# Two quarters of each attention batch weighed by GpSimd, and ScalarE copying transposed rows, in a two-layer graph network

## The chip, the cores and the metric

One core of a Trainium2 chip. A core has five engines with a queue each: TensorE (PE in the profile), VectorE (DVE), ScalarE (ACT), GpSimd (POOL) and SyncE (SP), which only issues transfers here. Engines meet through semaphores. The metric is device time in microseconds; lower is better. The kernel before takes 3026.36 us, the median of 3 runs (3024.7 to 3030.7).

## The reference

Two layers over a graph of 3125 nodes with 256 features each. The part that the change touches is cut out here: the graph attention of the first layer (8 heads of 32), its sum with the skip path, and the gating rows of the last block, from which scores for 4 experts come.

```python
q, k, v = (x @ Wq + bq), (x @ Wk + bk), (x @ Wv + bv)        # 8 heads of 32
alpha = jnp.einsum('ehc,ehc->eh', q[dst], k[src]) / jnp.sqrt(jnp.float32(C))
amax = jax.ops.segment_max(alpha, dst, num_segments=n)
ex = jnp.exp(alpha - amax[dst])
attn = ex / jax.ops.segment_sum(ex, dst, num_segments=n)[dst]
out = jax.ops.segment_sum(v[src] * attn[:, :, None], dst, num_segments=n)
out = out + x @ Ws + bs                                      # skip path
...
h = (x_flat @ W_gat).reshape(M, HEADS, NUM_EXPERTS)          # 4 heads x 4 experts
a_src = (h * att_src).sum(-1)
a_dst = (h * att_dst).sum(-1)
```

## The kernel before

Nodes lie in 25 blocks of 128 (`NB`), one node a partition; `k.X` holds them all. Edges, sorted by the node they end in, are cut into 440 steps of 128 edges (`T1`), one edge a partition. Every stage is a block of five programs, one for each engine, whose order is written out by hand; nothing is reordered.

**attention** (lines 899 to 1260) goes through the steps in 28 batches of 16 (`B16`), each of four quarters of 4 steps (`Q4`). GpSimd gathers the key and value rows of each step into a ring of 32 steps (`at_kv`; line 949), and waits before each until TensorE has summed the step that had the place (`summed`) and VectorE has multiplied to within 12 steps (`multiplied`). TensorE fetches query rows with one-hot matrices (`fetch`, line 1041); VectorE multiplies them with the keys (`multiply`, 1138), sums over each head (`reduce`, 1147), finds the running maximum over edges of a node with scans (1231 to 1249) and subtracts it (`at_below`, 1255), once a batch. ScalarE takes the exponential of the four quarters into the last 8 columns of `at_kv` (1014, `exped`). Then the value rows are weighed by it: quarters 0, 1 and 3 by VectorE in one instruction of 128x1024 each (`weight`, 1156, `weighted`), quarter 2 by ScalarE in 32 small ones (1003, `weighed`). TensorE sums weighed rows into nodes with one-hot matrices (`attend`, 1066) and VectorE adds them to the accumulator (`add`, 1167), two steps at a time. Weighing and adding of batch j go beside the scores of batch j + 1, in the turn that follows `at_below` of batch j.

In that turn VectorE's order is: multiply, `hot_n` (the one-hot matrix for a later fetch), `rescale` of the accumulator, weight quarter 0, reduce, weight quarter 1, add 0, reduce, add 1, add 2, multiply, add 3, multiply, weight quarter 3, add 4, reduce, add 5, two multiplies, reduce, add 6, add 7, the scans. TensorE's is: two fetches, attend 0, a fetch, attend 1 to 3, a fetch, attend 4 and 5, and so on; attend 2 and 3 take quarter 1, 6 and 7 quarter 3.

**combine0** (1263 to 1350) makes, block by block, node + attention / denominator + skip path. ScalarE normalises (`c_xn`, line 595 in a helper), GpSimd adds the bias to `X` (1289), TensorE transposes the normalised rows into PSUM (1297), VectorE copies them to SBUF (`keep`, 1329), TensorE multiplies (1307), VectorE divides, adds and adds (1339, 1341, 1343) and takes statistics (475).

**gate_rows** (2568 to 2668) normalises and transposes the same way (`gr_xn`, 2611), copies the transposed rows twice, once for its own matmul and once into `xnT` for the experts that follow (`keep`, 2639, 2640), multiplies by 16 weight columns (2621), and VectorE forms the two attention terms of each row from the 16 results (2651 to 2656). SP writes the rows to a table in memory (2599) and loads expert weights between.

Of the kernel before, what the change touches and what calls it, by code (L numbers as in the profile page):

```python
# [31 lines left out]
H1 = 8  # L32
# [854 lines left out]
def attention(nc, k, e, q_parts, kv_tab, acc):  # L887
# [9 lines left out]
    with Scope(nc) as s:  # L897
# [35 lines left out]
        weighed = s.sem("at_weighed")  # L933
# [7 lines left out]
        with nc.Block(no_gpsimd_drain=True) as block:  # L941
            @block.gpsimd
            def _(pool):
                for t in range(T1):
                    if t >= RING * Q4:
                        pool.wait_ge(summed, t - RING * Q4 + 1)
                    if t >= AHEAD + 2:
# [3 lines left out]
                        in_offset=bass.IndirectOffsetOnAxis(ap=e.src[:, t:t + 1], axis=0)).then_inc(got[t // Q4 % RING], 16)  # L951

# [70 lines left out]
            def _(pe):  # L1023
# [21 lines left out]
                def attend(j, *xs):  # L1045
                    for x in xs:
# [58 lines left out]
            def _(dve):  # L1105
# [87 lines left out]
                for j in range(batches + 1):  # L1193
# [8 lines left out]
                    weight(A, 1)  # L1202
# [11 lines left out]
                    weight(A, 3)  # L1214
# [48 lines left out]
def combine0(nc, k, acc, stats):  # L1263

    with Scope(nc) as s:
# [9 lines left out]
        with nc.Block(no_gpsimd_drain=True) as block:  # L1275
            @block.scalar
            def _(act):
                for i in range(0, NB // B5):
                    for j in range(B5):
                        act.wait_ge(turned, i * B5 + j + 1)  # L1280
                        normed_block(nc, k, act, i * B5 + j, xn[:, j, :], normed)
# [10 lines left out]
            def _(pe):  # L1292
# [7 lines left out]
                def turn(i, last=False):  # L1300
                    for j in range(B5):
# [3 lines left out]
                        pe.wait_ge(kept, b + 3)  # L1305
                        for c in range(KC):
# [11 lines left out]
            def _(dve):  # L1318
# [3 lines left out]
                dve.sem_inc(kept, 2)  # L1322
# [4 lines left out]
                def keep(b, j):  # L1327
                    dve.wait_ge(turned, b + B5 + 1)
                    v.tensor_copy(xT[:, j], ps_t[j % 2][:, 0:D].rearrange("p (c t) -> p c t", t=P)).then_inc(kept, 1)

                def turn(i, last=False):
                    c = Chain(dve, chain, i * (3 * B5) + 2)
                    for j in range(B5):
# [3 lines left out]
                        if not (last and j == B5 - 1):  # L1337
                            keep(b + 1, (j + 1) % B5)
# [7 lines left out]
                keep(0, 0)  # L1346
                for i in range(0, NB // B5 - 1):
                    turn(i)
                turn(NB // B5 - 1, last=True)
# [1220 lines left out]
def gate_rows(nc, k, h_tab, d_parts, xnT, row_cols, x1):  # L2570


    with Scope(nc) as s:
        xn = s.sb("gr_xn", [P, B5, D])
        xT = s.sb("gr_xT", [P, B5, KC, P])
        h = s.sb("gr_h", [P, B5, GW + H2])
        as_dst = s.sb("gr_as_dst", [P, NB, H2])
        pr = s.sb("gr_pr", [P, 2, 16])
# [3 lines left out]
        normed, turned, kept, done, ready, chain, spread = (  # L2582
            s.sem("gr_" + q) for q in ("normed", "turned", "kept", "done", "ready", "chain", "spread"))
        out = [s.sem(f"gr_out{j}") for j in range(B5)]
        PER = 4
        with nc.Block(no_gpsimd_drain=True) as block:
            @block.scalar
            def _(act):
                for i in range(0, NB // B5):
                    for j in range(B5):  # L2590
                        act.wait_ge(turned, i * B5 + j + 1)
                        normed_block(nc, k, act, i * B5 + j, xn[:, j, :], normed)

            @block.sync
            def _(sp):
                for i in range(0, NB // B5):
                    for j in range(B5):
                        sp.wait_ge(ready, i * B5 + j + 1)
                        sp.dma_start(h_tab[ds((i * B5 + j) * P, P), :], h[:, j, 0:GW]).then_inc(out[j], 16)
# [5 lines left out]
            def _(pe):  # L2605
                nc.tensor.matmul(ps_c[:, :], k.ones[0:1, :], k.gat_rows[:, :], start=True, stop=True).then_inc(spread, 1)
                def turned_block(b, j):
                    pe.wait_ge(normed, b + 1)
                    pe.wait_ge(kept, 2 * b + (4 if j == 0 else 2))
                    for c in range(KC):  # L2610
                        ins = nc.tensor.transpose(ps_t[j % 2][:, c * P:(c + 1) * P], xn[:, j, c * P:(c + 1) * P], k.ident[:, :])
                    ins.then_inc(turned, 1)

                def turn(i, last=False):
                    for j in range(B5):
                        b = i * B5 + j
                        if not (last and j == B5 - 1):
                            turned_block(b + 1, (j + 1) % B5)
                        pe.wait_ge(kept, 2 * b + 5)
# [738 lines left out]
```

## Time and profile before

| | us |
|---|---|
| median of 3 runs | 3026.36 |
| runs, lowest and highest | 3024.7, 3030.7 |
| the profiled execution | 3023.47 |
| its span, first to last instruction | 3021.7 |
| busy in the span: PE / DVE / ACT / POOL | 2281.1 / 2035.0 / 1375.9 / 1641.5 |
| attention stage | from 283.5 to about 1002 |
| combine0 | from about 1003 to 1062 |
| gate_rows | from about 2372 to 2419 |

A busy share is a mean over stages with different limits, so a stage is read by its own windows. In a row of a group of instructions stand line, engine, operation, result <- inputs, shapes and count, then busy time and mean ns of one, then the engine's idle time in front of them and what ended it. In a timeline row stand start, duration, engine, line, and in brackets the idle time before it with its releaser. Instructions of one engine may overlap by some tens of nanoseconds.

### The profile page before, as it was taken

To read this page: it belongs to the slowest core of one execution; us is meant where nothing else is said; L and a number is where in the kernel's file an instruction comes from. 1 tells how busy PE (TensorE), PEld (TensorE's weight loads), DVE (VectorE), ACT (ScalarE), POOL (GpSimd) and SP (SyncE) were. 2 spreads that over 40 slices of the span, in tenths; PEclk is the share of its full clock that TensorE was granted. 3 is DMA by queue.
4 is the path that set the end of the run, shared out by engine and by line. 5 is a ranking of instruction groups with operands and counts; after the bars stand their busy time and mean duration, and the time that the engine had idled before them with its cause. 6 is when DMAs were issued, how large, how long until landed. Compare 5 with 4: busy or idle time off the path is not lost. (4 is left out here: it accounts for less than half of the span.)

```text
span 3021.7 us, 41600 instructions
## 1 busy us (share of the span) xinstructions
PE 2281.1 (75%) x11076; PEld 1512.9 (50%) x11076; DVE 2035.0 (67%) x4208; ACT 1375.9 (46%) x4369; POOL 1641.5 (54%) x1754
## 2 busy tenths in 40 slices
PE   3997777777777656699965578777778788888785
PEld 2554455555555455556623223222337677777664
DVE  4564899999999888701075699999984722222586
ACT  0221566666666244321242588888972122222232
POOL 1544766666664204567776677777752077777200
PEclk8998788888888855599976799999989689989898
DMA  3212766666664022233232233333321211111004
GB/s 105 54 41 80 217 192 197 195 193 193 195 193 140 1 58 73 58 88 94 87 85 62 82 105 105 103 104 105 105 63 16 61 37 36 32 37 37 17 1 182
DMA packets 165629, 289.12 MB, mean 96 GB/s; under 512 B 55933, under 2 KB 99970, under 8 KB 165407
## 3 DMA queue, kind: packets, MB, share of 16 engines
q0 software_dynamic: 79344, 187.14, 22.8%
q1 hardware_dynamic: 73906, 80.60, 8.6%
q10 hardware_dynamic: 12156, 18.72, 1.7%
q8 instruction: 102, 1.67, 0.2%
q14 instruction: 121, 0.98, 0.1%
HBM read 250.08 MB, written 36.25 MB: 95 GB/s over the span
## 5 line engine op out<-in xcount | busy, mean ns | idle before, releaser
L949 POOL DMA_INDIRECT at_kv<-kv_tab,e_src x440 | 431.9, 981 | 265.5 <-PE at_a L1066 152.4
L2358 PE MATMUL cv_ps<-cv_msg,cv_hot 128*128 128x512 f32 x880 | 431.1, 632 | 145.3 <-DVE acc L2413 126.5
L2345 POOL DMA_INDIRECT cv_x<-x_tab,e_src x440 | 423.7, 963 | 147.7 <-issue 98.8
L2794 POOL DMA_INDIRECT gs_h<-h_tab,fc_q x312 | 295.1, 946 | 184.9 <-issue 93.6
L2358 PEld LDWEIGHTS cv_ps<-cv_msg,cv_hot 128*128 128x128 f32 x880 | 162.0, 198 | 414.1 <-ACT cv_msg L2371 252.6
L2009 POOL DMA_INDIRECT pairs<-gating_pair,gating_place x281 | 275.9, 982 | 149.0 <-issue 66.5
L2371 ACT ACTIVATE cv_msg<-cv_x,factors 128x64 f32<-128x64 f32 x1320 | 356.5, 333 | 0.0
L2413 DVE TENSOR_TENSOR acc<-acc,cv_ps 128x256 f32 x880 | 306.9, 412 | 6.5 <-PE cv_ps L2358 3.8
L2369 ACT ACTIVATE cv_msg<-cv_x,factors 128x256 f32<-128x256 f32 x440 | 217.8, 495 | 122.6 <-DMA cv_x<-x_tab,e_src 122.6
L1066 PE MATMUL at_a<-at_kv,at_hot_e 128*128 128x264 f32 x880 | 252.9, 416 | 13.9 <-ACT at_hot_e L993 9.9
L1041 PE MATMUL at_q<-q_parts,at_hot_n 128*128 x1320 | 228.2, 329 | 42.5 <-DVE at_hot_n L1128 21.1
L2751 ACT ACTIVATE gs_x_hid<-gs_x_h,x_b 128x128 f32<-128x128 f32 x320 | 91.5, 369 | 303.9 <-PE gs_x_h L2718 303.9
L2728 PE MATMUL gs_x_y<-x_w,gs_x_hid 128*128 128x256 f32 x640 | 171.6, 419 | 51.6 <-DVE gs_y L2758 51.5
L1041 PEld LDWEIGHTS at_q<-q_parts,at_hot_n 128*128 128x128 bf16 x1320 | 147.3, 113 | 112.7 <-issue 61.2
L1066 PEld LDWEIGHTS at_a<-at_kv,at_hot_e 128*128 128x128 f32 x880 | 163.7, 207 | 47.3 <-ACT at_hot_e L993 19.0
L1003 ACT ACTIVATE at_kv<-at_kv 128x32 f32<-128x32 f32 x864 | 185.6, 306 | 0.0
L1167 DVE TENSOR_TENSOR acc<-acc,at_a 128x528 f32 x220 | 154.0, 700 | 39.5 <-PE at_a L1066 31.9
L2871 DVE TENSOR_REDUCE gs_as_dst<-gs_d 128x32 f32<-128x96 f32 x39 | 10.1, 258 | 250.7 <-DMA gs_h<-h_tab,fc_q 250.7
L2728 PEld LDWEIGHTS gs_x_y<-x_w,gs_x_hid 128*128 128x128 f32 x640 | 128.7, 210 | 73.7 <-issue 46.9
L2718 PE MATMUL gs_x_h<-xnT,x_w 128*128 128x128 f32 x1280 | 161.0, 283 | 0.0
L2718 PEld LDWEIGHTS gs_x_h<-xnT,x_w 128*128 128x128 f32 x1280 | 157.9, 199 | 2.7
L1138 DVE TENSOR_TENSOR at_kv<-at_kv,at_q 128x512 f32<-128x512 f32 x220 | 147.2, 680 | 15.9 <-DVE at_ends L1240 6.1
(546 smaller groups left out, 4437.9 us busy)
## 6 DMA issues: line engine op xcount, KB each, us to landing
x_space<-in_L_ffn_w SPq DMA_DIRECT2D x16, 1024.0 KB, 7.0
at_rel_row<-e_rel_rows SPq DMA_DIRECT2D x55, 256.0 KB, 4.5
experts_out<-gs_y ACTq DMA_DIRECT2D x20, 512.0 KB, 2.7
x_y<-experts_out SPq DMA_DIRECT2D x20, 512.0 KB, 6.9
at_kv<-kv_tab,e_src POOLq DMA_INDIRECT x440, 3.7
cv_x<-x_tab,e_src POOLq DMA_INDIRECT x440, 2.8
kv_tab<-p_qkv SPq DMA_DIRECT2D x25, 256.0 KB, 2.0
gs_h<-h_tab,fc_q POOLq DMA_INDIRECT x312, 2.4
```

The lines of the kernel that those rows point to most:

```text
L949: nc.gpsimd.indirect_dma_start(out=kv[:, t % (RING * Q4), 0:2 * D], out_offset=None, in_=kv_tab, in_offset=bass.IndirectOffsetOnAxis(ap=e. ...
L1041: ins = nc.tensor.matmul(ps_q[dd % 3][:, u, :], hot_n[:, t // Q4 % NHOT, t % Q4 * P:(t % Q4 + 1) * P], q_parts[:, ds(b, 1), n, :].rearrang ...
L1066: nc.tensor.matmul(to, hot_e[:, t // Q4 % NEDGE, t % Q4, :], kv[:, t % (RING * Q4), D:2 * D + H1], start=(u == 0), stop=(u == 1), skip_gro ...
L2009: nc.gpsimd.indirect_dma_start(out=pairs, out_offset=bass.IndirectOffsetOnAxis(ap=place_i[:, c:c + 1], axis=0), in_=pair[:, c, :], in_offs ...
L2345: nc.gpsimd.indirect_dma_start(out=xg[:, i % RT, u, :], out_offset=None, in_=x_tab, in_offset=bass.IndirectOffsetOnAxis(ap=e.src[:, t:t + ...
L2358: nc.tensor.matmul(ps[u % R][:, :], hot[:, i % 2, u, :], msg[:, i % 2, u, :], start=True, stop=True).then_inc(summed, 1)
L2369: nc.scalar.activation(msg[:, h, u, 0:D], xg[:, i % RT, u, :], ACT.Copy, scale=factor[:, t:t + 1, 0])
L2371: ins = nc.scalar.activation(msg[:, h, u, D + m * M:D + (m + 1) * M], xg[:, i % RT, u, 0:M], ACT.Copy, scale=factor[:, t:t + 1, 1 + m])
L2413: v.tensor_tensor(row, row, ps[u % R][:, n * D:(n + 1) * D], ALU.add).then_inc(added, 1)
L2718: ins = self.nc.tensor.matmul(self.ps_h[e % 2][:, f * P:(f + 1) * P], self.x1.w1[:, e, c, f * P:(f + 1) * P], self.xnT[:, c, b * P:(b + 1) ...
L2728: ins = self.nc.tensor.matmul(self.ps_y[e % 2][:, 0:D], self.hid[:, e % 2, f, :], self.x1.w2[:, e, f, :], start=(f == 0), stop=(f == FX // ...
L2794: nc.gpsimd.indirect_dma_start(out=hg[:, i % RT, u, :], out_offset=None, in_=h_tab, in_offset=bass.IndirectOffsetOnAxis(ap=e.src[:, i * U ...
```

## The change

Three edits. In attention, GpSimd weighs quarters 1 and 3 of each batch in one `tensor_tensor` each, in place of VectorE; these stand in GpSimd's queue among the gathers, in front of the gathers of steps 0 and 4 of the batch two further on. TensorE waits for them on a semaphore of their own. In combine0, ScalarE copies the transposed rows from PSUM to SBUF in place of VectorE, each copy behind the normalisation of the next block; TensorE and ScalarE wait explicitly for ring places that VectorE's order protected before. In gate_rows, ScalarE makes one copy straight into `xnT`, which the matmul then reads; the attention terms come from the matmul itself, with 8 more weight columns that VectorE multiplies once beforehand (24 columns in place of 16); VectorE then only copies 20 and 4 columns a block out of PSUM.

```diff
 # attention, GpSimd
+                def weigh(j, x):
+                    hh = 4 * j + x
+                    if hh >= halves:
+                        return
+                    pool.wait_ge(exped, hh + 1)
+                    rows = kv[:, slot(hh), D:2 * D].rearrange("p u (h d) -> p u h d", d=HD)
+                    nc.gpsimd.tensor_tensor(rows, rows, wide(kv[:, slot(hh), 2 * D:2 * D + H1].unsqueeze(3), [P, Q4, H1, HD]),
+                                            ALU.mult).then_inc(pooled, 1)
                 for t in range(T1):
+                    if t >= 2 * B16 and t % B16 in (0, 4):
+                        weigh(t // B16 - 2, 1 + t % B16 // 2)
                     if t >= RING * Q4:
                         pool.wait_ge(summed, t - RING * Q4 + 1)
...
+                for j in range((T1 - 1) // B16 - 1, batches):
+                    weigh(j, 1)
+                    weigh(j, 3)
 # attention, TensorE
+                        elif p // 2 % 2 == 1:
+                            pe.wait_ge(pooled, p // 8 * 2 + p // 4 % 2 + 1)
                         else:
-                            pe.wait_ge(weighted, p // 8 * 3 + (0, 1, 0, 2)[p // 2 % 4] + 1)
+                            pe.wait_ge(weighted, p // 8 + 1)
 # attention, VectorE
                     weight(A, 0)
                     reduce(S, 0)
-                    weight(A, 1)
...
                     multiply(at + 5)
-                    weight(A, 3)
                     add(i, 4)
 # combine0, ScalarE (gate_rows has the same without the wait on done, into xnT)
+                norm(0)
+                for b in range(NB):
+                    norm(b + 1)
+                    act.wait_ge(turned, b + B5 + 1)
+                    if b >= B5:
+                        act.wait_ge(done, b - B5 + 1)
+                    nc.scalar.activation(xT[:, b % B5], ps_t[b % B5 % 2][:, 0:D].rearrange("p (c t) -> p c t", t=P), ACT.Copy).then_inc(kept, 1)
 # combine0, TensorE
+                        if b >= B5:
+                            pe.wait_ge(chain, 2 + 3 * (b - B5 + 1))
 # combine0, VectorE
-                        if not (last and j == B5 - 1):
-                            keep(b + 1, (j + 1) % B5)
 # gate_rows, TensorE
+                    turned_block(b + 2)
+                    pe.wait_ge(kept, b + 1)
...
+                        ins = nc.tensor.matmul(ps_h[b % B5][:, 0:GW + H2], xnT[:, c, b * P:(b + 1) * P], w[:, c, :], start=(c == 0),
+                                               stop=(c == KC - 1))
 # gate_rows, VectorE
+                v.tensor_copy(w[:, :, 0:16], k.gat_w[:, :, :])
+                for x in range(2):
+                    ins = v.tensor_tensor(pr[:, x], k.gat_w[:, :, :], wide(row_cols[:, x * 16:(x + 1) * 16].unsqueeze(1), [P, KC, 16]), ALU.mult)
...
+                    v.tensor_copy(h[:, j, :], ps_h[j][:, 0:GW]).then_inc(ready, 1)
+                    v.tensor_copy(as_dst[:, b, :], ps_h[j][:, GW:GW + H2]).then_inc(taken, 1)
-                    v.tensor_copy(xT[:, j], ps_t[j % 2][:, 0:D].rearrange("p (c t) -> p c t", t=P)).then_inc(kept, 1)
-                    v.tensor_copy(xnT[:, :, ds(b * P, P)], ps_t[j % 2][:, 0:D].rearrange("p (c t) -> p c t", t=P)).then_inc(kept, 1)
...
-                        c.link(v.tensor_copy(h[:, j, 0:16], ps_h[j][:, 0:16]))
-                        v.tensor_tensor(pr[:, 0], h[:, j, 0:16], row_cols[:, 0:16], ALU.mult)
-                        c.link(v.tensor_tensor(pr[:, 1], h[:, j, 0:16], row_cols[:, 16:32], ALU.mult))
-                        c.link(v.tensor_reduce(h[:, j, 16:24], pr[:, :, :].rearrange("p a (h e) -> p (a h) e", e=NX), AX.X, ALU.add))
-                        dve.sem_inc(ready, 1)
-                        c.link(v.tensor_copy(as_dst[:, ds(b, 1), :].rearrange("p a h -> p (a h)"), h[:, j, GW:GW + H2]))
```

## Rows read from the trace of the kernel before

**Rows 1.** Windows: stretch, busy us (count) by engine, TensorE clock, DMA share, GB/s.
```profile
340.00:960.00 620.00, 470.19 (x2373) 326.57 (x2371) 573.12 (x1105) 382.59 (x1423) 386.85 (x396) 0.83 0.66 193
1003.00:1062.00 59.00, 39.93 (x152) 28.27 (x151) 55.45 (x128) 14.33 (x25) 18.47 (x25) 0.85 0.00 1
2372.00:2417.00 45.00, 36.10 (x152) 29.34 (x151) 37.38 (x179) 14.07 (x25) 0.00 (x0) 0.50 0.37 100
```
**Rows 2.** Two lines of VectorE: count, ns min/median/max, first and last start.
```profile
L1255 DVE TENSOR_TENSOR at_below<-at_score,at_t x28: 267/267/289, 316.8 to 991.3; 128x128 f32<-128x128 f32 x28
L1156 DVE TENSOR_TENSOR at_kv<-at_kv x83: 1204/1216/1272, 318.4 to 994.3; 128x1024 f32<-128x1024 f32 x83
```
**Rows 3.** Timeline of VectorE in one attention turn.
```profile
647.64 1.22 DVE L1156 TENSOR_TENSOR at_kv<-at_kv 128x1024 f32<-128x1024 f32 x1
649.26 0.70 DVE L1167 TENSOR_TENSOR acc<-acc,at_a 128x528 f32 x1 [0.40 <-PE at_a L1066]
...
654.84 1.20 DVE L1156 TENSOR_TENSOR at_kv<-at_kv 128x1024 f32<-128x1024 f32 x1
656.10 0.70 DVE L1167 TENSOR_TENSOR acc<-acc,at_a 128x528 f32 x1
```
**Rows 4.** Timeline of GpSimd in the same turn.
```profile
642.55 0.95 POOL L949 DMA_INDIRECT at_kv<-kv_tab,e_src  x1 [0.30 <-issue]
648.85 0.95 POOL L949 DMA_INDIRECT at_kv<-kv_tab,e_src  x1 [5.36 <-PE at_a L1066]
650.10 0.95 POOL L949 DMA_INDIRECT at_kv<-kv_tab,e_src  x1 [0.30 <-issue]
...
655.11 1.76 POOL L949 DMA_INDIRECT at_kv<-kv_tab,e_src  x1 [0.30 <-issue]
```
**Rows 5.** Groups of GpSimd over the span; the second by line, ns min/median/max.
```profile
L949 POOL DMA_INDIRECT at_kv<-kv_tab,e_src x440 | 431.9, 981 | 265.5 <-PE at_a L1066 152.4 <-issue 82.9 <-POOLq L843 18.9
L1289 POOL TENSOR_TENSOR X<-X,c_bias x25: 723/726/929, 1004.1 to 1046.1; 128x256 f32<-128x256 f32 x25
L689 POOL TENSOR_TENSOR p_rest<-p_qkv,p_part 128x256 f32<-128x256 f32 x25 | 16.8, 671 | 2.0
L3351 POOL MEMSET const-float32-1.0<- 128x1 f32 x1 | 0.1, 105 | 0.0
```
**Rows 6.** Timeline of ScalarE and TensorE in the turn of rows 3.
```profile
643.53 0.59 ACT L1014 ACTIVATE at_kv<-at_below 128x32 f32<-128x32 f32 x4 [0.59 <-DVE at_below L1255]
644.74 2.74 PE L1041 MATMUL at_q<-q_parts,at_hot_n 128*128 x12 [0.52 <-DVE at_hot_n L1128]
647.49 1.56 PE L1066 MATMUL at_a<-at_kv,at_hot_e 128*128 128x264 f32 x4
```
**Rows 7.** combine0: a line of VectorE, then timelines of GpSimd and VectorE.
```profile
L1339 DVE TENSOR_TENSOR acc<-acc,c_rd x25: 406/416/952, 1006.4 to 1060.5; 128x256 f32<-128x256 f32 x25
...
1012.45 0.73 POOL L1289 TENSOR_TENSOR X<-X,c_bias 128x256 f32<-128x256 f32 x1 [0.36 <-ACT c_xn L595]
...
1012.48 0.97 DVE L1341 TENSOR_TENSOR X<-X,acc 128x256 f32<-128x256 f32 x1
...
1014.29 0.41 DVE L1329 COPY c_xT<-c_t 128x256 f32<-128x256 f32 x1
1014.61 0.41 DVE L1339 TENSOR_TENSOR acc<-acc,c_rd 128x256 f32<-128x256 f32 x1
```
**Rows 8.** gate_rows: a line of VectorE, timelines of ScalarE and TensorE; last, another stage's PSUM copy.
```profile
L2651 DVE COPY gr_h<-gr_ps_h x25: 161/165/174, 2374.8 to 2415.2; 128x16 f32<-128x16 f32 x25
...
2371.75 4.11 ACT L595 ACTIVATE gr_xn<-X,shift,rstd 128x256 f32<-128x256 f32 x8 [1.14 <-PEq L2623]
...
2397.10 0.66 PE L2611 MATMUL gr_t<-ident,gr_xn 128*128 128x128 f32 x2 [1.08 <-DVE xnT L2640]
...
2398.27 0.67 PE L2611 MATMUL gr_t<-ident,gr_xn 128*128 128x128 f32 x2
...
L1828 ACT ACTIVATE ef_h<-so_t x25: 372/384/384, 1078.1 to 1117.4; 128x256 f32<-128x256 f32 x25
```

More of the change, by code:

```diff
@@ L1325, in _, with turn @@
                 c.link(v.reciprocal(rd[:, :, :], rd[:, :, :]))
-                def keep(b, j):
-                    dve.wait_ge(turned, b + B5 + 1)
-                    v.tensor_copy(xT[:, j], ps_t[j % 2][:, 0:D].rearrange("p (c t) -> p c t", t=P)).then_inc(kept, 1)
-                def turn(i, last=False):
+                def turn(i):
                     c = Chain(dve, chain, i * (3 * B5) + 2)
@@ L1345, in turn @@
                     assert c.n == 3 * B5
-                keep(0, 0)
-                for i in range(0, NB // B5 - 1):
+                for i in range(0, NB // B5):
                     turn(i)
-                turn(NB // B5 - 1, last=True)
                 stats.end(dve)
@@ L2581, in gate_rows @@
         ps_c = s.ps("gr_c", [P, 80])
-        normed, turned, kept, done, ready, chain, spread = (
-            s.sem("gr_" + q) for q in ("normed", "turned", "kept", "done", "ready", "chain", "spread"))
+        normed, turned, kept, done, ready, taken, chain, spread = (
+            s.sem("gr_" + q) for q in ("normed", "turned", "kept", "done", "ready", "taken", "chain", "spread"))
         out = [s.sem(f"gr_out{j}") for j in range(B5)]
-        PER = 4
         with nc.Block(no_gpsimd_drain=True) as block:
@@ L2642, in turn @@
-                def turn(i, first=False, last=False):
-                    c = Chain(dve, chain, i * (PER * B5) + 1)
-                    for j in range(B5):
-                        b = i * B5 + j
-                        if not (last and j == B5 - 1):
-                            keep(b + 1, (j + 1) % B5)
-                        if not first:
-                            dve.wait_ge(out[j], i * 16)
-                        dve.wait_ge(done, b + 1)
-                        c.link(v.tensor_copy(h[:, j, 0:16], ps_h[j][:, 0:16]))
-                        v.tensor_tensor(pr[:, 0], h[:, j, 0:16], row_cols[:, 0:16], ALU.mult)
-                        c.link(v.tensor_tensor(pr[:, 1], h[:, j, 0:16], row_cols[:, 16:32], ALU.mult))
-                        c.link(v.tensor_reduce(h[:, j, 16:24], pr[:, :, :].rearrange("p a (h e) -> p (a h) e", e=NX), AX.X, ALU.add))
-                        dve.sem_inc(ready, 1)
-                        c.link(v.tensor_copy(as_dst[:, ds(b, 1), :].rearrange("p a h -> p (a h)"), h[:, j, GW:GW + H2]))
-                    assert c.n == PER * B5
@@ L2658, in _ @@
-                keep(0, 0)
-                turn(0, first=True)
-                for i in range(1, NB // B5 - 1):
-                    turn(i)
-                turn(NB // B5 - 1, last=True)
-                c = Chain(dve, chain, NB * PER + 1)
+                c.link(v.tensor_copy(row_cols[:, :], ps_c[:, :]))
+                v.tensor_copy(w[:, :, 0:16], k.gat_w[:, :, :])
+                for x in range(2):
+                    ins = v.tensor_tensor(pr[:, x], k.gat_w[:, :, :], wide(row_cols[:, x * 16:(x + 1) * 16].unsqueeze(1), [P, KC, 16]), ALU.mult)
@@ new lines, in _ @@
+                c.link(ins)
+                for x in range(2):
+                    ins = v.tensor_reduce(w[:, :, 16 + x * H2:16 + (x + 1) * H2], pr[:, x].rearrange("p c (h e) -> p c h e", e=NX), AX.X, ALU.add)
+                    ins.then_inc(chain, 1)
+                c.n += 2
+                for b in range(NB):
+                    j = b % B5
+                    if b >= B5:
+                        dve.wait_ge(out[j], b // B5 * 16)
+                    dve.wait_ge(done, b + 1)
+                    v.tensor_copy(h[:, j, :], ps_h[j][:, 0:GW]).then_inc(ready, 1)
+                    v.tensor_copy(as_dst[:, b, :], ps_h[j][:, GW:GW + H2]).then_inc(taken, 1)
```

73 lines of the change are left out of this document (37 added, 36 removed).

## The prediction

> **What bounds the kernel now.** The change touches three stages, so I read each by itself. First the windows table over the middle of the attention stage: VectorE is busy 573 of 620 us, TensorE 470, GpSimd 387 [rows 1]. VectorE looks like the bound. Then the turn of one batch (16 steps of 128 edges). `at_below` is written once a batch, 28 times from 316.8 to 991.3 us, so 27 turns take 24.98 us each [rows 2]. Then who waits inside a turn: VectorE waits 0.40 us for the first `add` on TensorE's `at_a`, and for nothing in front of the later add shown [rows 3]. GpSimd rests once a turn, 5.36 us, from the end of a gather at 643.50 to 648.85, until TensorE frees the first ring place [rows 4]. That rest looks like the room for the two weighings that it is given. It is smaller than it looks: the gather group stands at 440 pieces of mean 981 ns with 82.9 us of "issue" idle between them [rows 5], and the gathers that follow each other start 1.25 us apart (648.85 and 650.10) [rows 4]. Sixteen of them are 20.0 us of the 25.0, so 5.0 us a turn are free, no more.
>
> In combine0 VectorE is busy 55.5 of 59 us [rows 1]; its 25 blocks go by in (1060.5 - 1006.4)/24 = 2.25 us each [rows 7]. In gate_rows the blocks take (2415.2 - 2374.8)/24 = 1.68 us [rows 8], VectorE 37.4 and TensorE 36.1 of 45 us busy, and TensorE's granted clock is 0.50, its 1.2 GHz level [rows 1].
>
> **The attention stage.** Off VectorE go 55 weighings (quarters 1 and 3; 83 stand in the trace, 28 of quarter 0) of median 1.216 us [rows 2], 66.9 us in all, 2.43 a full turn. What is late next? Quarter 1's weighing lies from 647.64 to 648.86, ahead of the first `add` at 649.26, and that add waits for `at_a`, which TensorE begins at 647.49 and has done at 649.05 [rows 3, 6]. TensorE comes to it only after 12 query matmuls of 2.74 us that waited for `hot_n` [rows 6]. So this removal turns into a longer wait in front of the same add: worth nothing. Quarter 3's weighing (654.84, followed by an add at 656.10) [rows 3] has no such wait behind it: 1.2 us a turn are gained on VectorE's side. Its own turn would be 23.8 us.
>
> What is added to GpSimd does not stand in the trace: a multiply of 128x1024 with two inputs. The nearest rows are its 128x256 additions, median 726 ns with a fp32 result, 671 ns mean for another with one, and a fill of one column at 105 ns [rows 5]. Four times 726 is 2.90 us, the upper end. With 105 ns taken as the fixed part, 105 + 4 x 621 = 2.59 and 105 + 4 x 566 = 2.37 us, the lower end. I take 2.5 us, between these two, as the shape is four times as long and the fixed part is paid once. (VectorE's own 1.216 us for the same shape would be a gain, but for 128x256 GpSimd's 726 ns are 1.7 times VectorE's median of 416 [rows 5, 7].)
>
> The turn of GpSimd's queue is then 20.0 + 2 x 2.5 = 25.0 us, and nothing in it is free any more. The order matters. Quarter 1's multiply waits for `exped`, ScalarE's four exponentials of 0.59 us at 643.53 [rows 6], and all gathers two batches on stand behind it; quarter 3's stands behind four gathers. Gathers that start under a VectorE multiply with two SBUF inputs run longer: the one at 655.11 took 1.76 us against 0.95, and its neighbour weighing ended at 656.04 [rows 3, 4]. Over the 440 the mean is 981 ns against 950 for one that meets nothing [rows 4, 5], 31 x 16 = 0.5 us a turn. Quarter 0's weighing on VectorE stays and can do this still, and the multiplies can meet it too; I keep 0.5 (bounds 0, and 0.8 as for the gather named). So the turn becomes 25.5 us, GpSimd's and no longer VectorE's. I expect VectorE to wait about 1.7 us a turn in front of the third add, for the matmuls of quarter 1. A gather that comes later has cover: the first of a turn is multiplied only at the turn's end (`multiply(at + 8)`), the last in the next turn. So the delay of one gather costs nothing; the queue's length costs.
>
> Over the 26 turns in which gathers run: 26 x (25.5 - 25.0) = +13 us. Behind the last gather three weighings are left for an idle GpSimd, so VectorE's tail loses three of 1.2 us and gains some waiting: -3. **Attention: +10 us**, bounds from 2 x 2.37 and no meeting (20.0 + 4.74 = 24.74: 26 x -0.24 - 3 = -9) to 2 x 2.90 and 0.8 (26.6: 26 x 1.6 - 3 = +39).
>
> The Trainium skill, "GPSIMD Engine Reference", section 3.1, gives 4497 ns for an addition of 2048 fp32 columns on GpSimd. Half of it, 2.25 us, is an estimate from that page, and no row here shows this length; the turn would be 25.0 us, the stage -3 us instead of +10, and the whole 3004 instead of 3016.9.
>
> **combine0.** VectorE loses one PSUM copy a block; the next instruction starts 0.32 us behind it (1014.29 to 1014.61) [rows 7], as the ends overlap, so 25 x 0.32 = -8 us if VectorE stays the bound. ScalarE takes it: its own normalisation, eight in 4.11 us [rows 8], is 0.51 a block, and its copy of 128x256 from PSUM elsewhere takes 384 ns median [rows 8]: 0.9 of a turn of 1.9, so it is hidden, and TensorE with 39.9 of 59 us busy [rows 1], 1.6 a block, fits as well. The new waits are for a ring five blocks deep: TensorE for VectorE's last addition of five blocks before, ScalarE for a matmul as far back; behind them stand only later blocks. What can eat the gain is the meeting with GpSimd's bias additions. At 1012.45 one of 0.73 us starts, VectorE's addition at 1012.48 then takes 0.97 instead of 0.42 [rows 7]. Up to 0.55 a block could be lost, or none; a faster loop meets more of them than now. **-6.5 us**, bounds 0 and -8.
>
> **gate_rows.** Off VectorE go two copies out of PSUM, two products, a sum and a copy a block, with a wait behind nearly each; two short reads of PSUM remain, the first as `gr_h` now, 165 ns [rows 8]. The weight columns are multiplied beforehand, once, six short instructions beside the first normalisations and transposes; uncovered they would cost six of some 0.2 us. ScalarE has 0.51 + 0.38 = 0.9 a block. TensorE: when it waited for nothing, transposes started at 2397.10 and 2398.27, 1.17 us apart at the low clock, and its matmuls get 24 columns for 16. So TensorE bounds: 25 x (1.68 - 1.17) = **-13 us**. The ends: 25 x (1.68 - 0.9) = -19.5 if the clock rises and ScalarE bounds; 0 if ScalarE's copy only takes VectorE's place in the chain from transposes to matmuls and the block stays at 1.68 [rows 8]. SP's table writes and expert weight loads are issued behind the blocks and move earlier with them; the next stage starts from the last write, so the gain is kept.
>
> **The sum.** Against the profiled execution's own 3023.47 us (span 3021.7): +10 - 6.5 - 13 = -9.5, 3014.0. The median of the runs, 3026.36, is 2.9 higher than this execution, so 3016.9 is forecast, -0.31%.
>
> **The rivals.** (a) GpSimd is slower than I price it: a multiply of 2.90 us with 0.8 of meeting, +39 in attention, 3026.4 + 39 - 19.5 = 3046 us. The sign turns at a turn of 25.87 us, a multiply of 2.69 us, where attention's +19.5 eats the gain of both node stages. For it: its queue has no rest left; against it: the fixed part is paid once. (b) GpSimd is cheap: 2.37 and no meeting, -9 in attention, 2998 us. VectorE's 23.8 would not be reached either. (c) VectorE is held in attention, not GpSimd's queue: if each multiply catches one `hot_n`, rescaling or weighing of VectorE for half its length, the turn is 25.0 - 1.2 + 2 x 1.25 = 26.3, 26 x 1.3 - 3 = +31: 3038 us. The row of 0.97 us speaks for it [rows 7]; against it, in the order worked out above both multiplies fall beside adds and reductions, one of whose inputs is in PSUM or which have one input. The Trainium skill, "SBUF — State Buffer", section "Who interferes with whom", says that a VectorE instruction with two SBUF inputs or in a two-port mode and a GpSimd instruction that reads SBUF block each other for the whole instruction; 0.97 us is as that rule has it, and no row shows it for `hot_n`. (d) The node stages don't shorten as ScalarE's copy only takes the place of VectorE's: gate_rows stays at 1.68 us a block, and the sum is +10 - 6.5 = +3.5: 3030 us.
>
> **Chances.** Forecast 0.45, (a) 0.18, (b) 0.18, (c) 0.11, (d) 0.08. A measurement can tell 0.2% (6 us) from no change here. Of the forecast four fifths lie below 3020.3; (b) all of it; (d) a quarter: faster 0.56. Same, 3020.3 to 3032.4: a fifth of the forecast, half of (c), most of (d), a little of (a): 0.22. Slower 0.22. The range from 2997 (below b) to 3044 leaves out the far half of (a) and of (b).
>
> **What would show it.** In the attention stage: GpSimd busy over nine tenths of the slices and no rest of 5 us; turns of 25.5 us in `at_below`; multiplies of 2.5 us; VectorE idle before the `acc` additions some 2 us a turn, released by TensorE. Turns below 24.8 or above 26 refute the price. In combine0: 25 blocks at 1.9 to 2.0 us, TENSOR_TENSOR on VectorE of up to 0.97 us. In gate_rows: 1.2 us a block, with TensorE rather than VectorE never at rest. A gate_rows block of 1.6 us or a `hot_n` above 1 us would make the prediction wrong.

## The result and the profile after

The change makes the kernel slower. It takes 3056.9 us in the median (3052.5 to 3058.5) against 3025.5 us for the kernel before beside it: a ratio of 1.0099, 95% interval 1.0081 to 1.0116. The forecast was 3016.9 us, a gain of 0.31%. The profiled execution took 3058.5 us with a span of 3056.7.

| | before | after |
|---|---|---|
| one turn of attention, 27 of them, us | 24.98 | 26.87 |
| combine0, one block of 25, us | 2.25 | 2.05 |
| gate_rows, one block of 25, us | 1.68 | 1.15 |

Five lines of the views of single tiles give the three rows after and the two groups on which the rest turns (count, ns min/median/max, first and last start). The turn is (1042.6 - 317.1)/27, where [rows 2] gave 24.98; a block is the span of its line over 24.

```profile
L1268 DVE TENSOR_TENSOR at_below<-at_score,at_t x28: 267/267/287, 317.1 to 1042.6; 128x128 f32<-128x128 f32 x28
...
L1194 DVE SCALAR_TENSOR_TENSOR acc<-at_shrink,acc x27: 167/2495/2502, 345.3 to 1044.0; 128x8 f32 x27
...
L950 POOL TENSOR_TENSOR at_kv<-at_kv x55: 1912/1924/2168, 324.6 to 1043.4; 128x1024 f32<-128x1024 f32 x55
...
L1356 DVE TENSOR_TENSOR acc<-acc,c_rd x25: 407/753/928, 1057.8 to 1106.9; 128x256 f32<-128x256 f32 x25
...
L2670 DVE COPY gr_h<-gr_ps_h x25: 178/179/180, 2423.7 to 2451.3; 128x20 f32<-128x20 f32 x25
```

GpSimd's multiply takes 1.92 us, less than the lower bound of the prediction. But line 1194, the first instruction of `rescale`, which touches eight columns, has a median of 2.495 us. Its shortest is 0.167 us; before, all 27 took 0.166 to 0.169. The windows table (busy us by engine, TensorE's granted clock, DMA share, GB/s) has the same stretch as [rows 1], then combine0 and gate_rows:

```profile
340.00:960.00 620.00, 467.41 (x2205) 318.15 (x2205) 535.78 (x983) 354.91 (x1311) 440.81 (x414) 0.76 0.61 181
1058.00:1108.00 50.00, 31.25 (x143) 23.41 (x141) 47.46 (x99) 19.31 (x45) 16.45 (x23) 0.92 0.00 1
2423.00:2452.00 29.00, 28.19 (x144) 28.07 (x143) 6.49 (x52) 19.10 (x45) 0.00 (x0) 0.50 0.53 149
```

In attention no engine is full: VectorE falls from 573 to 536 us (its held time counts as busy), GpSimd rises to 441 only, and TensorE's clock falls from 0.83 to 0.76. Time is lost in waits. The timelines of one turn, in which `at_below` starts at 639.38, show them (start, us, engine, line, in brackets the idle time before and its releaser):

```profile
640.51 1.07 POOL L959 DMA_INDIRECT at_kv<-kv_tab,e_src  x1 [0.30 <-DVE at_kv L1153]
641.60 1.93 POOL L950 TENSOR_TENSOR at_kv<-at_kv 128x1024 f32<-128x1024 f32 x1
646.66 0.98 POOL L959 DMA_INDIRECT at_kv<-kv_tab,e_src  x1 [3.14 <-PE at_a L1081]
...
641.05 2.50 DVE L1194 SCALAR_TENSOR_TENSOR acc<-at_shrink,acc 128x8 f32 x1 [0.16 <-DVE at_shrink L1191]
643.81 1.21 DVE L1171 TENSOR_TENSOR at_kv<-at_kv 128x1024 f32<-128x1024 f32 x1
647.47 0.71 DVE L1182 TENSOR_TENSOR acc<-acc,at_a 128x528 f32 x1 [1.32 <-PE at_a L1081]
651.00 0.70 DVE L1182 TENSOR_TENSOR acc<-acc,at_a 128x528 f32 x1 [0.30 <-PE at_a L1081]
654.61 0.70 DVE L1182 TENSOR_TENSOR acc<-acc,at_a 128x528 f32 x1 [0.62 <-PE at_a L1081]
...
645.17 2.10 PE L1081 MATMUL at_a<-at_kv,at_hot_e 128*128 128x264 f32 x4 [1.32 <-DVE at_kv L1171]
```

Read from the top. The rescaling starts at 641.05, while a gather runs; the multiply stands from 641.60 to 643.53; the rescaling ends at 643.55, 0.02 us behind it. So it did 0.17 us of work and was held for 2.33. In 16 of the 27 turns it takes 2.3 to 2.5 us so, in two 1.25; in four more the multiply holds `hot_n`, just ahead of it, for 2.7 us, and in one the second instruction of `rescale`, for 2.8. The weighing of quarter 0 stands behind it, TensorE waits 1.32 us for that weighing, and its sum then takes 2.10 us where it took 1.56 [rows 6]. `add` 0 starts 8.09 us behind `at_below`; before, with `at_below` at 643.23, it was 649.26 - 643.23 = 6.03 [rows 3]. `add` 4 starts 15.23 us behind it; before it was 656.10 - 643.23 = 12.87 [rows 3]. GpSimd still rests 3.14 us in the turn, so its queue isn't full. The two rows of before from which these differences start, `at_below` and the rescaling:

```profile
643.23 0.27 DVE L1255 TENSOR_TENSOR at_below<-at_score,at_t 128x128 f32<-128x128 f32 x1
...
644.90 0.17 DVE L1179 SCALAR_TENSOR_TENSOR acc<-at_shrink,acc 128x8 f32 x1 [0.16 <-DVE at_shrink L1176]
```

### The profile page after: what moved, and what is told of

It reads as the page before. It is cut to its first block and busy times, and to the rows that moved or that the text cites. A ratio compares the mean times of both kernels' runs of the same rounds, so it can differ in the third digit from the quotient of the medians.

```text
span 3056.7 us, 41512 instructions
## 1 busy us (share of the span) xinstructions
PE 2301.2 (75%) x11075; PEld 1524.1 (50%) x11076; DVE 2002.3 (66%) x4008; ACT 1395.8 (46%) x4419; POOL 1738.6 (57%) x1809
## 5 line engine op out<-in xcount | busy, mean ns | idle before, releaser
L959 POOL DMA_INDIRECT at_kv<-kv_tab,e_src x440 | 422.3, 960 | 225.5 <-PE at_a L1081 109.2
L1081 PE MATMUL at_a<-at_kv,at_hot_e 128*128 128x264 f32 x880 | 265.2, 432 | 42.7 <-DVE at_kv L1171 39.0
L1054 PE MATMUL at_q<-q_parts,at_hot_n 128*128 x1320 | 244.9, 346 | 44.7 <-DVE at_kv L1153 23.2
L1054 PEld LDWEIGHTS at_q<-q_parts,at_hot_n 128*128 128x128 bf16 x1320 | 154.6, 119 | 123.0 <-issue 67.0
```

Source lines behind the costliest of these rows:

```text
L959: nc.gpsimd.indirect_dma_start(out=kv[:, t % (RING * Q4), 0:2 * D], out_offset=None, in_=kv_tab, in_offset=bass.IndirectOffsetOnAxis(ap=e. ...
L1054: ins = nc.tensor.matmul(ps_q[dd % 3][:, u, :], hot_n[:, t // Q4 % NHOT, t % Q4 * P:(t % Q4 + 1) * P], q_parts[:, ds(b, 1), n, :].rearrang ...
L1081: nc.tensor.matmul(to, hot_e[:, t // Q4 % NEDGE, t % Q4, :], kv[:, t % (RING * Q4), D:2 * D + H1], start=(u == 0), stop=(u == 1), skip_gro ...
```

## The experiments

The theories. T1: a GpSimd instruction on SBUF holds VectorE's rescaling, as in rival (c) ("port" in the expectations). T2: GpSimd's queue is too long. T3: TensorE waits for quarters that GpSimd weighs. N: the node edits cost part of the loss. T4, that ScalarE and TensorE and not VectorE set the moment of `add` 4, came up on the way. A turn is always the span of `at_below` over 27; kernels without a ratio were run once and are compared by their traces.

| kernel | turn, us | median or one run, us | ratio to before, 95% interval |
|---|---|---|---|
| e1_attention | 26.88 | 3074.7 | 1.0170 (1.0152 to 1.0188) |
| e2_nodes | 25.03 | 3001.5 | 0.9926 (0.9909 to 0.9943) |
| e3_behind | 24.93 | 2999.4 | 0.9916 (0.9898 to 0.9935) |
| e4_quarter3 | 24.95 | 3006.7 | 0.9943 (0.9924 to 0.9963) |
| e5_fill | 25.42 | 3019.5 | one run |
| e7_one_input | 26.87 | 3055.2 | one run |
| e8_early3 | 24.91 | 3002.9 | 0.9926 (0.9909 to 0.9943) |
| e9_order | 23.80 | 2970.1 | 0.9815 (0.9795 to 0.9834) |
| e10_order_alone | 24.63 | 2994.8 | 0.9897 (0.9880 to 0.9914) |
| e12_scalar_half | 24.49 | 2991.8 | one run |
| e13_tensor_half | 25.55 | 3013.0 | one run |
| e11_both | 24.11 | 2987.7 | one run |

### The two halves of the change

e1_attention takes the node edits out of the changed kernel, e2_nodes the attention edit.

```diff
 # e1_attention: combine0 and gate_rows as before, for example
-                    nc.scalar.activation(xT[:, b % B5], ...).then_inc(kept, 1)
+                    v.tensor_copy(xT[:, j], ...).then_inc(kept, 1)
 # e2_nodes: attention as before
-                    if t >= 2 * B16 and t % B16 in (0, 4):
-                        weigh(t // B16 - 2, 1 + t % B16 // 2)
+                    weight(A, 1)
...
+                    weight(A, 3)
```

> The kernel before with the attention edit alone. Theory T1 (port): GpSimd's multiply of quarter 1 meets VectorE's rescaling of the accumulator in every turn and holds it for 2.3 us, and nothing outside attention has a part in the loss. Then attention keeps its turn of 26.9 us and the kernel is some 50 us slower than before: about 3075 us, 1.6 per cent. Rival N: the node edits cost part of the loss (later starts, other weights' transfers), although their own blocks went faster. Then this kernel stands nearer to before than 35 us, below 3060. In both the line of the rescaling shows about 2.50 us.

> The kernel before with the combine0 and gate_rows edits alone. Theory T1: blocks of 2.0 and 1.15 us as in the changed kernel, -5 and -13 us, and attention as before with turns of 25.0 us: about 3007 us, 0.6 per cent faster. Without GpSimd's lateness out of attention nothing else moves. Rival N: less than 10 us are gained, 3016 us or more, as the time is given back behind the stages. If combine0 gains the full 8 us, the meetings with GpSimd's bias additions are fewer than in the changed kernel.

T1 holds and N falls: 1.70% of 3023 us are +51 us for attention, 0.74% are -22 us for the nodes, and their sum, +29, is the +30 us of the whole change. The rescaling has a median of 2.30 us in e1_attention, 2.50 at most. In e2_nodes combine0 has blocks of (1055.1 - 1006.9)/24 = 2.01 us, and gate_rows, by the row below, of (2399.7 - 2372.1)/24 = 1.15 us:

```profile
L2657 DVE COPY gr_h<-gr_ps_h x25: 178/179/180, 2372.1 to 2399.7; 128x20 f32<-128x20 f32 x25
```

### The same work, a little later in the turn

```diff
 # e3_behind: GpSimd, in weigh
+                    if x == 1:
+                        pool.wait_ge(weighted, j + 1)
                     pool.wait_ge(exped, hh + 1)
```

> The changed kernel with one wait more: GpSimd starts quarter 1's multiply only when VectorE has weighed quarter 0, about 2 us later in the turn, so that it no longer starts beside the rescaling. Theory T1 (port): the rescaling falls from 2.50 back to 0.17 us, quarter 0 is weighed 2.3 us earlier, GpSimd's rest of 3.1 us takes up the delay, and the turn falls to 24.0 to 24.6 us: attention -60 to -70 us, the kernel near 2990 us (2984 to 3000). Rival T2 (GpSimd's queue bounds): the multiply and all gathers behind it come 2 us later, so the turn grows by up to 2 us, to 28 to 29 us, about 3100 us. Rival T3 (TensorE waits for quarters weighed by GpSimd): quarter 1 comes later still in front of the third add, the turn stays at 26.9 or grows by less than 1 us: 3055 to 3080 us.

One more wait takes the ratio from 1.0099 to 0.9916, some 55 us. The line of the rescaling:

```profile
L1196 DVE SCALAR_TENSOR_TENSOR acc<-at_shrink,acc x27: 166/168/169, 345.8 to 992.7; 128x8 f32 x27
```

GpSimd and VectorE in a turn whose `at_below` starts at 644.57:

```profile
648.08 1.91 POOL L952 TENSOR_TENSOR at_kv<-at_kv 128x1024 f32<-128x1024 f32 x1 [1.32 <-DVE at_kv L1173]
654.96 1.93 POOL L952 TENSOR_TENSOR at_kv<-at_kv 128x1024 f32<-128x1024 f32 x1
...
650.83 0.70 DVE L1184 TENSOR_TENSOR acc<-acc,at_a 128x528 f32 x1 [1.76 <-PE at_a L1083]
655.92 1.12 DVE L1145 TENSOR_SCALAR at_hot_n<-at_rel_row,count_col 128x512 bf16<-128x512 bf16 x1
657.44 0.70 DVE L1184 TENSOR_TENSOR acc<-acc,at_a 128x528 f32 x1 [0.39 <-PE at_a L1083]
```

The multiply starts 3.51 us behind `at_below` here, in place of 2.22. No rescaling is held in any turn, and T2 and T3 are refuted as causes of the loss. But the gain hoped for, a turn of 24.0 to 24.6, is not there: with 24.93 us against 25.03 in e2_nodes the attention edit is worth next to nothing. VectorE now waits 1.76 us for the sum of quarter 0, where quarter 1's weighing stood. The multiply of quarter 3 holds `hot_n` (1.12 us for 0.35), and `add` 4 starts at 12.87 us behind `at_below`, to the hundredth as before.

### Only quarter 3 on GpSimd

```diff
 # e4_quarter3
-                    if t >= 2 * B16 and t % B16 in (0, 4):
+                    if t >= 2 * B16 and t % B16 == 4:
                         weigh(t // B16 - 2, 1 + t % B16 // 2)
 # VectorE
+                    weight(A, 1)
```

> The changed kernel with quarter 1 weighed by VectorE again; GpSimd weighs quarter 3 alone. Theory T1: without the first multiply nothing meets the rescaling, which takes 0.17 us; the one multiply left touches hot_n by 0.2 us; VectorE's turn is that of before less 0.6 to 1.2 us for quarter 3: 23.8 to 24.5 us, the kernel near 2990 us (2980 to 2998). Rival T2 (queue): 1.9 us less in GpSimd's queue, the turn falls by as much, to 25.0 us: 3008 us, no better than the node edits alone. Rival T3: half of the quarters that TensorE waits for are gone, the turn falls by half of the loss of 1.9 us, to 25.9 us: 3032 us.

A miss for T1: 24.95 us, the number that T2 gave, though not by the queue, as GpSimd rests 3.07 us in the turn shown. The multiply of quarter 3 meets `hot_n` squarely, which ends 0.16 us behind it:

```profile
654.18 1.93 POOL L950 TENSOR_TENSOR at_kv<-at_kv 128x1024 f32<-128x1024 f32 x1
...
654.77 1.50 DVE L1142 TENSOR_SCALAR at_hot_n<-at_rel_row,count_col 128x512 bf16<-128x512 bf16 x1
656.85 0.70 DVE L1181 TENSOR_TENSOR acc<-acc,at_a 128x528 f32 x1 [0.57 <-PE at_a L1080]
```

`at_below` starts at 643.98 here, so `add` 4 comes 12.87 us behind it for the third time. In each of the three kernels this is also the least value over 25 turns, and more than half of them have it to 0.01 us. That it doesn't move in before, e3 and e4 suggested T4: something other than VectorE sets it.

### What holds the rescaling

In place of quarter 1's multiply, GpSimd fills or copies 2048 columns that nobody needs any more; quarter 1 is then left unweighed.

```diff
 # e5_fill; e7_one_input has tensor_copy(keys, keys)
                     pool.wait_ge(exped, hh + 1)
+                    if x == 1:
+                        keys = kv[:, hh % RING * Q4:hh % RING * Q4 + 2 * Q4, 0:D]
+                        nc.gpsimd.memset(keys, 0.0).then_inc(pooled, 1)
+                        return
```

> The changed kernel in which GpSimd, at the place of quarter 1's multiply, only fills 2048 columns a partition that hold keys no longer needed (a write that reads nothing); quarter 1 stays unweighed, so this part is left out. The fill should take 1 to 2 us and start beside the rescaling as the multiply did. Theory T1a (VectorE is held by the reads of a GpSimd instruction): the rescaling falls back to 0.17 us and the turn to 24.9 us, about 3000 us. Rival T1b (any GpSimd instruction that touches SBUF holds it): the rescaling stays held for what is left of the fill, 1 to 2 us, and the turn stays near 26 us. Rival T2 (length of GpSimd's queue): the rescaling is untouched but the turn stays above 25.5 us.

> As the fill, but GpSimd copies the same 2048 columns onto themselves: one input read from SBUF, about 2 us; quarter 1 stays unweighed here too. Theory T1a (reads): the rescaling is held for the copy's remaining length, 1.5 to 2.5 us in place of 0.17, and the turn is near 26.5 us. Rival T1c (only a GpSimd instruction with two inputs holds VectorE): the rescaling takes 0.17 us and the turn is 24.9 us.

The copy does all that the multiply did: a turn of 26.87 us and a rescaling of 2.26 us in the turn shown. So it isn't the multiply's second input, nor weighing at all. Copy and rescaling of e7_one_input:

```profile
641.24 1.91 POOL L951 COPY at_kv<-at_kv 128x2048 f32<-128x2048 f32 x1
...
640.92 2.26 DVE L1198 SCALAR_TENSOR_TENSOR acc<-at_shrink,acc 128x8 f32 x1 [0.16 <-DVE at_shrink L1195]
```

The fill separates reading from writing. The rescaling is held in no turn, as T1a had it; twice it stands wholly inside a fill and takes its 0.17 us. But the turn of 25.42 us lies between the theories, since in five turns the fill meets `hot_n` and holds it, 2.6 us for 0.35. The weighing of quarter 0, which has both inputs in SBUF too, lies beside a fill in 20 turns and takes 1.22 us in each. The three cases in e5_fill:

```profile
980.17 1.80 POOL L951 MEMSET at_kv<- 128x2048 f32 x1 [7.88 <-ACT at_kv L1031]
...
980.88 0.17 DVE L1198 SCALAR_TENSOR_TENSOR acc<-at_shrink,acc 128x8 f32 x1 [0.16 <-DVE at_shrink L1195]
...
646.09 1.82 POOL L951 MEMSET at_kv<- 128x2048 f32 x1
...
645.45 2.62 DVE L1147 TENSOR_SCALAR at_hot_n<-at_rel_row,count_col 128x512 bf16<-128x512 bf16 x1
...
394.49 1.83 POOL L951 MEMSET at_kv<- 128x2048 f32 x1
...
394.28 1.22 DVE L1175 TENSOR_TENSOR at_kv<-at_kv 128x1024 f32<-128x1024 f32 x1
```

So a GpSimd instruction that reads SBUF holds the rescaling, which has two inputs there; one that only writes holds `hot_n`, which reads one tensor, in bf16, and neither the rescaling nor the weighing.

### Out of the way of every collision

```diff
 # e8_early3, on e4_quarter3
-                    if t >= 2 * B16 and t % B16 == 4:
-                        weigh(t // B16 - 2, 1 + t % B16 // 2)
+                    if t >= 2 * B16 and t % B16 == 2:
+                        weigh(t // B16 - 2, 3)
```

> The changed kernel with quarter 1 weighed by VectorE, and quarter 3's multiply on GpSimd two gathers earlier in the turn, so that it runs beside additions that read PSUM and no longer beside hot_n. Theory T1 alone (the collisions are all that stands between the edit and its gain): hot_n falls from 566 to 350 to 380 ns mean, add 4 follows it at once, and the turn falls by the 1.2 us of quarter 3's weighing to 23.8 us: 2968 us. Rival T4 (ScalarE's one-hot matrix for quarter 2, which TensorE waited 0.25 us for before and 0.58 us when quarter 3 was moved alone, is what add 4 waits for, 12.9 us behind at_below in each of these kernels): hot_n falls as said, the wait in front of add 4 grows to about 1.2 us, and the turn stays at 24.8 to 25.0 us: 2998 to 3002 us.

T4: `hot_n` fell to a mean of 390 ns, and the turn stayed at 24.91 us. First VectorE, ScalarE and TensorE in the turn whose `at_below` starts at 642.06:

```profile
653.78 0.55 DVE L1142 TENSOR_SCALAR at_hot_n<-at_rel_row,count_col 128x512 bf16<-128x512 bf16 x1
655.01 0.70 DVE L1181 TENSOR_TENSOR acc<-acc,at_a 128x528 f32 x1 [0.69 <-PE at_a L1080]
...
652.86 0.72 ACT L1005 ACTIVATE at_hot_e<-at_away_e,ones 128x512 f32<-128x512 f32 x1
...
652.90 0.97 PE L1053 MATMUL at_q<-q_parts,at_hot_n 128*128 x6 [0.56 <-DVE at_kv L1152]
653.82 1.05 PE L1080 MATMUL at_a<-at_kv,at_hot_e 128*128 128x264 f32 x4
```

Then the same sum and `add` 4 in the turn whose `at_below` starts at 617.16:

```profile
628.72 1.16 PE L1080 MATMUL at_a<-at_kv,at_hot_e 128*128 128x264 f32 x4 [0.81 <-ACT at_hot_e L1005]
...
630.03 0.70 DVE L1181 TENSOR_TENSOR acc<-acc,at_a 128x528 f32 x1 [1.89 <-PE at_a L1080]
```

In the first, two chains reach the sum of quarter 2 almost together. ScalarE builds its one-hot matrix only behind 6.9 us of weighing, done at 653.58; TensorE fetches query rows first, done at 653.87. In the second, TensorE has fetched and waits for the matrix. The wait in front of `add` 4 goes from turn to turn, 0.69 us here and 1.89 there; its mean over the 25 turns from 341.74 on is 1.26, the 1.2 that T4 expected, against 0.21 before. So the time taken off VectorE came back as a wait in front of this one add, which again comes no earlier than 12.87 us behind `at_below`.

### The order around it

```diff
 # e9_order, on e8_early3. ScalarE
                     weigh(j, (0, 1))
+                    edge_hot(4 * j + 2)
                     weigh(j, (2, 3))
-                    edge_hot(4 * j + 2)
 # TensorE
-                            pe.wait_ge(weighed, Q4 * (p // 8 + 1))
+                            pe.wait_ge(weighed, Q4 * (p // 8) + 2 * (p % 2 + 1))
...
-                    attend(i, 1, 2, 3)
+                    attend(i, 1, 2, 3, 4)
                     fetch(at + 7)
-                    attend(i, 4, 5)
+                    attend(i, 5)
```

> As e8_early3, and ScalarE builds the one-hot matrix of quarter 2 between the two halves of its weighing, with TensorE summing the first half of quarter 2 before the fetch that stood ahead of it. Theory T4: the wait in front of add 4 goes, and the turn falls by quarter 3's 1.2 us to 23.6 to 24.0 us: some -30 us, 2965 to 2976 us, faster than all others. Rival T5 (GpSimd's gathers or TensorE bound the turn at 25 us anyway): the turn stays above 24.6 us, above 2990 us.

> The node edits and the new order on ScalarE and TensorE of e9_order, with all three quarters weighed by VectorE as before. Theory T4: VectorE then has no wait to lose, as its own work of the turn still holds quarter 3's 1.2 us, which covered ScalarE's matrix; the turn is 24.6 to 25.0 us and the kernel near 2998 us (2992 to 3002): only both together give the gain. Rival T6 (the order alone makes e9_order fast, and the moved weighing has no part): the turn is near 23.8 us, 2970 us.

> e8_early3 with ScalarE's half of the new order alone: the one-hot matrix of quarter 2 comes some 3.4 us earlier, TensorE's order is kept. Theory T4a (ScalarE's matrix is what add 4 waits for): the turn falls to about 23.9 us. Theory T4b (the chain multiply, fetch, sum in TensorE's order reaches add 4 nearly as late: its sum began 0.2 us behind the matrix): the turn falls by no more than 0.3 us, to 24.6 to 24.9 us.

> e8_early3 with TensorE's half of the new order alone: the first half of quarter 2 is summed ahead of the fetch, ScalarE's order is kept. Theory T4a: no gain, as the sum then waits for ScalarE's matrix at 11.5 us behind at_below, and the fetch behind it comes later: turn 24.7 to 25.2 us. Theory T4c (TensorE's order alone was late): the turn falls to about 23.9 us.

e9_order is faster than both kernels, by 1.85% against before, with the turn as T4 had it: 23.80 us. In the turn whose `at_below` starts at 652.65, `add` 4 comes 11.64 us behind it, 1.23 earlier, and no longer waits behind `hot_n`. The span of `at_below`, then VectorE in that turn:

```profile
L1268 DVE TENSOR_TENSOR at_below<-at_score,at_t x28: 267/268/287, 316.4 to 958.9; 128x128 f32<-128x128 f32 x28
```

```profile
664.03 0.35 DVE L1142 TENSOR_SCALAR at_hot_n<-at_rel_row,count_col 128x512 bf16<-128x512 bf16 x1
664.29 0.70 DVE L1181 TENSOR_TENSOR acc<-acc,at_a 128x528 f32 x1
```

Against e2_nodes (25.03) the weighing moved alone gains 0.12 us a turn, the order alone 0.40, both 1.23: T6 falls, and for the whole gain each needs the other. The halves of the order, on e8_early3 (24.91), say the same; both keep TensorE's finer wait on `weighed`. ScalarE's alone gains 0.42, a little more than T4b allowed, and `add` 4 still waits 0.88 us behind fetch and sum. TensorE's alone loses 0.64, more than expected, as the sum waits for ScalarE's matrix and the fetch now stands behind that sum: in the mean `add` 4 comes 0.30 us later than in e8_early3, and `add` 5 0.56. e13_tensor_half, TensorE and VectorE:

```profile
657.66 1.84 PE L1080 MATMUL at_a<-at_kv,at_hot_e 128*128 128x264 f32 x4 [1.79 <-ACT at_hot_e L1005]
...
659.65 0.70 DVE L1181 TENSOR_TENSOR acc<-acc,at_a 128x528 f32 x1 [2.18 <-PE at_a L1080]
```

### Both quarters again

```diff
 # e11_both: e3_behind with the order of e9_order, and
-                    if t >= 2 * B16 and t % B16 in (0, 4):
-                        weigh(t // B16 - 2, 1 + t % B16 // 2)
+                    if t >= 2 * B16 and t % B16 in (0, 2):
+                        weigh(t // B16 - 2, 1 + t % B16)
```

> The new order with both quarters on GpSimd: quarter 1's multiply behind VectorE's weighing of quarter 0, quarter 3's two gathers later, so that neither meets the rescaling or hot_n. GpSimd's queue is then 16 gathers at 1.25 us and two multiplies of 1.93 us, 23.9 us without any rest, plus the wait for quarter 0's weighing. Theory T2 (now the queue bounds): turn 24.2 to 24.6 us, later than e9_order by 0.4 to 0.8 us: 2980 to 2992 us. Rival: VectorE, freed of another 1.2 us, bounds below the queue: the turn is under 23.8 us, below 2970 us.

The turn is 24.11 us, just short of the 24.2 expected and later than e9_order. Now GpSimd's queue is full, and T2 holds here: from 342.6 to 921.1 us no idle time in it is longer than the 0.31 us between two gathers. In the turn shown below it goes from the last gather ahead of a multiply to the multiply with 0.02 us between, and VectorE's freed time comes back as a wait of 1.47 us.

```profile
660.37 0.95 POOL L961 DMA_INDIRECT at_kv<-kv_tab,e_src  x1 [0.30 <-issue]
661.34 1.92 POOL L952 TENSOR_TENSOR at_kv<-at_kv 128x1024 f32<-128x1024 f32 x1
...
661.85 0.70 DVE L1184 TENSOR_TENSOR acc<-acc,at_a 128x528 f32 x1 [1.47 <-PE at_a L1083]
```

The 0.31 us a turn are 8 us of the 18 between the two kernels; the rest lies behind attention, in a single run, and isn't explained.

## Why the prediction was wrong

**Right: the node stages.** combine0's 2.05 us lie just outside the 1.9 to 2.0 at the slow end, gate_rows' 1.15 beside the 1.17 forecast; together they were put at -19.5 us, and e2_nodes measured -22. TensorE bounds gate_rows as said: 28.2 of 29 us busy, at clock 0.50. The meetings with GpSimd's bias additions are there: the division of combine0 has a median of 753 ns in the changed kernel, 416 before [rows 7]. In e2_nodes it has 409 ns with blocks of 2.01 us, so the median alone doesn't measure what they cost.

**Wrong, and decisive: "both multiplies fall beside adds and reductions".** This was the sentence against rival (c), and with it went the sign. Its failure could be read in the rows of before. The multiply of quarter 1 waits for `exped`. ScalarE has given it for all four quarters by 643.53 + 0.59 = 644.12 (quarter 1 is the second of them), and GpSimd has been at rest since 643.50 [rows 4, 6]. So the multiply would start at 644.1 at the latest and, with the 1.92 us measured since, run to 646.0. In that stretch VectorE issues `hot_n`, the rescaling (644.90, shown above) and the weighing of quarter 0, all ahead of the first weighing in [rows 3]:

```profile
644.26 0.35 DVE L1128 TENSOR_SCALAR at_hot_n<-at_rel_row,count_col 128x512 bf16<-128x512 bf16 x1
...
645.38 1.22 DVE L1156 TENSOR_TENSOR at_kv<-at_kv 128x1024 f32<-128x1024 f32 x1
```

I had placed the multiply by its number in the queue, in front of the turn's gathers, and not by the moment at which it can start. In the changed kernel that moment is later than `exped`: the multiply starts 2.22 us behind `at_below`, as a gather still stands in front of it, and only in the last two turns, without gathers, 0.7 us behind. It meets the rescaling in both cases. A `hot_n` above 1 us, which the prediction named as a sign against itself, is there with 2.7.

Rival (c)'s price was of the right kind and too small: 2 x 1.25 us held less 1.2, 3038 us. Measured were 2.33 us on one instruction, and no credit of 1.2.

The Trainium skill, "SBUF — State Buffer", section "Who interferes with whom", has the cases: a VectorE instruction with two SBUF inputs meets GpSimd instructions that read and not those that only write, one in a two-port mode meets both, and the other side waits for the whole instruction. The rescaling's 2.50 us beside a multiply and 0.17 beside a fill agree with it. `hot_n`'s 2.62 us beside a fill agree with it if `hot_n` runs in a two-port mode, which no row shows in another way.

**Wrong: the attention stage is GpSimd's queue, +10 us.** It is +51. The multiply was sized at 2.5 us (2.37 to 2.90) and takes 1.92. The bounds took 105 ns as the fixed part of a 128x256 addition of 726 ns; with 1.92 us for four times the columns it is an estimated (4 x 0.726 - 1.924)/3 = 0.33 us. The queue therefore kept 3.14 us of rest and set nothing. "No rest of 5 us" came true, and says little, as a rest of 3 is enough. VectorE does wait for TensorE, but not the 1.7 us in front of the third add: 0.30 us stand there (651.00), 1.32 in front of the first and 0.62 in front of the fifth. Where the queue does bound, in e11_both, the prediction's sum comes out with the measured price: a multiply adds 1.80 us to the queue, and 20.0 + 2 x 1.80 + 0.5 is 24.1 us, the turn of that kernel.

**Wrong: "Quarter 3's weighing ... has no such wait behind it: 1.2 us a turn are gained".** In e8_early3, with both collisions all but gone, quarter 3's removal gives 0.12 us against e2_nodes. The reason was in TensorE's timeline of before, which I didn't read that far:

```profile
654.79 1.16 PE L1066 MATMUL at_a<-at_kv,at_hot_e 128*128 128x264 f32 x4 [0.25 <-ACT at_hot_e L993]
```

The sum for `add` 4 waited for ScalarE's matrix and ended at 655.95; `add` 4 started at 656.10. The slack was 0.15 us, not 1.2. That nothing waited in front of the add [rows 3] only meant that the weighing just covered the other chain. In other turns of before it didn't: the wait there is 0.21 us in the mean of 25 turns, and 0.76 in the one that starts at 391.74.

**Right: quarter 1's removal is worth nothing.** In e3_behind the wait in front of `add` 0 is 1.76 us where the weighing had been, and the add starts 6.26 us behind `at_below` instead of 6.03.

**The loss, term by term.** In the turn shown, `add` 0 is later by 2.06 us: TensorE's sum starts 1.53 later, as it now waits for the held weighing and no longer for its own fetch, and runs 0.54 longer. From there to `add` 4 another 0.30 us is lost, in spite of quarter 3's removal. The mean over 27 turns is 1.89, 51 us. The longer sum comes with a lower granted clock, 0.76 in the stretch against 0.83; e7_one_input, with the same wait, has 0.76, and e3_behind, without it, 0.82. So here it comes with the hold and goes with it. It isn't a mark of the hold: e9_order, the fastest, has 0.78 in the same stretch with a single rescaling held.

## What to carry to other kernels

When work moves to GpSimd, place it on the time axis by what lets it start, the event that it waits for or the end of what stands in front of it in the queue, whichever is later, and list VectorE's instructions for its whole length from there: an instruction of 0.17 us there can cost all of GpSimd's 1.9. An instruction's removal is worth no more than the slack of the next latest input of its successor, and that slack is read on the engine that makes that input, not from the idle time of the engine that is relieved. When a relieved engine gives nothing back, look for a time that doesn't move between variants (12.87 us here, in before, e3_behind, e4_quarter3 and e8_early3) and reorder the engines that set it. One turn's rows can mislead about a wait: it went from 0.61 to 1.90 us between the turns of one kernel, so take its mean.

## What the runs showed of the hardware

- The hold begins before the GpSimd instruction's recorded start. A rescaling that started 0.55 us ahead of a multiply was held; one that started 0.72 us ahead (395.99 in the changed kernel) took 0.17. It isn't the gather in between that holds: in e5_fill one runs beside the rescaling in most turns, as at 393.80, and it takes 0.17 us.
- A fill of 2048 columns (1.82 us), a copy of 2048 (1.90) and a two-input multiply of 1024 (1.92) cost GpSimd about the same, and each one held some VectorE instruction for its full length.
- A multiply costs the queue less than its duration: in e3_behind the gathers around the one at 654.96 start at 654.00 and 657.05, 3.05 us apart instead of 1.25, so it adds 1.80 us.
